# Experts stage of a four-layer kernel: the second batch's norm applied by GpSimd, four result tiles, routing one block earlier

## The chip, the cores and the metric

The kernel runs on one core of one Trainium2 chip. The metric is the device time of one launch in microseconds (us), the median of several runs. Engines are named as in the profile: PE (TensorE), DVE (VectorE), ACT (ScalarE), POOL (GpSimd), SP (SyncE, which issues DMAs). PE's clock has two levels, 2.4 and 1.2 GHz; the granted clock of a stretch is given as a share of the higher.

## The reference

Four sublayers on x of 2 batches x 1024 tokens x 256 features, each as `x = x + f(layernorm(x))`: a Mamba-2 block with an MLP, a gated MLP with table weights, causal attention (16 heads of 128), and a mixture of experts. Only the last matters here:

```python
logits = h @ router_weight.T + router_bias
top_vals, top_idx = jax.lax.top_k(logits, TOP_K)          # 2 of 8 experts
top_w = jax.nn.softmax(top_vals, axis=-1)
...
gate_up = jnp.einsum('th,ehj->etj', h, gate_up_proj) + gate_up_proj_bias[:, None, :]
gate, up = gate_up[..., ::2], gate_up[..., 1::2]          # clipped at 7
act = (up + 1.0) * gate * jax.nn.sigmoid(gate * ALPHA)
expert_out = jnp.einsum('eti,eih->eth', act, down_proj) + down_proj_bias[:, None, :]
out = jnp.einsum('te,eth->th', scores, expert_out)
```

Here h is the layer norm of x: (x - mean) / sqrt(var + 1e-5) over the 256 features of a token.

## The kernel before, in words

Everything is one program with an order written out by hand for each engine; engines meet through semaphores. Fp32 products are made of three passes over a high and a low part (lines 53 to 55). Attention works batch by batch; within a batch it goes over eight pairs of heads. The last pair of the second batch (the section `last`) is planned by events: at each chunk c of its 24, `moe(c)` adds what the table `MOE_AT["last"]` names, such as a third of an expert's weights to be split (`moe_weights`) or the first two blocks of the experts stage (`moe_open`).

The experts stage (`moe_stage`) does not multiply each token with all experts. Tokens are sorted by expert into slots: a batch has J = 23 blocks of 128 slots, each of one expert; two batches have N = 46 blocks. A token's normed row is **scattered** by GpSimd into its slot in DRAM (`r.scatter`, line 2187, an indirect DMA for each tile of 128 tokens and each of the two choices, so 16 for a batch, with a tagging of the rows, lines 2182 and 2183, ahead of each eight). SP loads the rows of a block back (line 2323). Then block n goes over the engines so:

- PE turns the rows (line 2372) and multiplies them with gate and up (`gate_up`, from line 2385 on); for the first eight blocks it also waits for the low parts of the next expert's weights (`weights.low`, GpSimd, line 2246; the high parts are ACT's, line 2239).
- DVE makes the low part of the rows of block n + 1 (`moe_xt_lo`, line 2408), then takes `moe_gate` and `moe_up` out of PSUM (lines 2597, 2598), makes `moe_th` (2600, after ACT's tanh) and `moe_hidden` (2604), and `moe_ht_lo` of the block before (2609). In this document **block n begins on DVE with the `moe_xt_lo` that it makes first**, so the profile shows a block's start as a row of line 2408.
- PE turns `moe_hidden` (2439) and multiplies it with the down weights (2447 on); ACT scales the result into one of YR = 3 tiles `moe_y` (line 2510), and **GpSimd stores it** with an indirect DMA (line 2529). ACT waits until the store of three blocks earlier has landed before it writes a tile again.

The second batch's norm and routing are done beside the blocks of the first batch, from the table LATE: entry n lists what follows block n on every engine. `stats` is the norm's statistics of a group of 512 tokens (DVE, four BN_STATS of line 155, four aggregations, then the root on GpSimd, line 174); `apply` writes the four normed tiles (DVE, line 205); `turn` transposes half a group (PE 2464, ACT 2494, DVE 2571); `rows`, `logits`, `first`, `second`, `ranks`, `blocks`, `place`, `weigh`, `experts` are the routing on PE and DVE; the eight `scatter` entries are two scatters each.

```python
LATE = {0: [("stats", 0)], 1: [("apply", 0), ("stats", 1)], 2: [("turn", 0), ("apply", 1)], 3: [("turn", 1)], 4: [("turn", 2)],
        5: [("turn", 3), ("rows", 0)], 6: [("rows", 1)], 7: [("logits", 0), ("first", 0)], 8: [("second", 0)],
        9: [("ranks", 0), ("blocks", 0)], 10: [("place", 0)], 11: [("weigh", 0), ("scatter", 0)],
        12: [("experts", 0), ("scatter", 1)], **{11 + m: [("scatter", m)] for m in range(2, 8)}}
```

GpSimd's own loop in block n: the low parts of an expert's weights (n = 2 to 5, for experts 4 to 7), the store of block n - 3, then the entry of LATE. The scatters wait for `r.placed`, which `place_rows` and `weigh` (line 2157) raise. The second batch's first block, 23, needs all 16 scatters landed.

## Time and profile before

| what | us |
| --- | --- |
| median of 3 runs (1829.34 to 1830.04) | 1829.86 |
| the profiled execution, its own time | 1826.51 |
| its span, first to last instruction | 1824.8 |
| busy: PE / DVE / ACT / POOL | 1590.1 / 1240.3 / 980.9 / 639.9 |
| mean granted clock of PE | 0.952 |

The experts stage is the last tenth: its first block's gate is at 1637.12 us of the span, its end is the end of the kernel. The profile was taken on one execution; durations and gaps of the rows below come from it. In a timeline a row is: start us, duration us, engine, line, operation, out<-in, shape, count, and in brackets how long the engine was idle before and who ended that.

### The profile page before, as it was taken

How to read it: one execution, taken by the hardware profiler on the slowest of the kernel's cores; microseconds unless marked ns; L12 is line 12 of the kernel's file. 1: busy time of each engine (PE TensorE's matmuls, PEld its weight loads, DVE VectorE, ACT ScalarE, POOL GpSimd, SP SyncE). 2: the span in 40 equal slices, each digit the busy share in tenths (PEclk: the TensorE clock that was granted, in tenths of full speed). 3: DMA queues.
4: the chain of work that ended last, by engine and by line, in shares of the span. 5: the costliest groups of instructions: out<-in, count | busy, mean ns of one | idle time of the engine just before them, and what ended most of it. 6: DMA issues, size and time to landing. Idle time of an engine off the chain costs nothing.

```text
span 1824.8 us, 30991 instructions
## 1 busy us (share of the span) xinstructions
PE 1590.1 (87%) x9354; PEld 1323.9 (73%) x9354; DVE 1240.3 (68%) x2789; ACT 980.9 (54%) x2093; POOL 639.9 (35%) x689
## 2 busy tenths in 40 slices
PE   3578778788999999999999998899999998888895
PEld 2345544577788878888888886688888887776684
DVE  6676564588875666666666666766666676768686
ACT  3355354344643366666657654557666665564453
POOL 5134335544333432232223221323232232555632
PEclk9789778899999999999999998999999999999998
DMA  4000001100010060000000000000000000133344
GB/s 111 1 1 1 1 1 47 58 18 12 7 21 1 19 151 13 24 23 23 0 23 23 6 13 28 1 25 25 23 18 5 23 23 6 47 110 100 110 141 133
DMA packets 78388, 64.60 MB, mean 35 GB/s; under 512 B 16656, under 2 KB 72704, under 8 KB 78288
## 3 DMA queue, kind: packets, MB, share of 16 engines
q1 hardware_dynamic: 74544, 53.08, 10.3%
q0 software_dynamic: 3744, 10.26, 1.6%
q8 instruction: 53, 0.87, 0.2%
q14 instruction: 47, 0.39, 0.1%
HBM read 44.89 MB, written 18.43 MB: 35 GB/s over the span
## 4 chain that ended last, share of the span: by engine, by line
PE 62%; DVE 19%; issue 6%; ACT 6%; DVEq 4%; POOL 2%; DMA 1%; SPq 0%; POOLq 0%; ACTq 0%
PE psum L53 10%; PE psum L54 9%; PE psum L55 9%; PE psum L1702 6%; PE psum L1715 3%; PE psum L1718 3%; PE psum L1716 3%; PE psum L1692 3%; PE psum L1694 3%; PE psum L1693 3%; DVE table_leaves L589 2%; DVE mamba_conv_sum L1127 2%; DVE mamba_mixed L1149 2%; DVE attn_probs L1823 1%; DVE gated_hidden L462 1%
## 5 line engine op out<-in xcount | busy, mean ns | idle before, releaser
L1900 POOL TENSOR_SCALAR attn_probs<-attn_probs,attn_inverse 128x128 f32<-128x128 f32 (+7 forms) x256 | 191.8, 749 | 514.9 <-DVE attn_inverse L1851 514.7
L1773 ACT ACTIVATE attn_probs<-attn_probs,attn_neg_max 128x128 f32<-128x128 f32 (+7 forms) x256 | 198.4, 775 | 147.9 <-DVE attn_neg_max L1823 146.6
L1768 ACT ACTIVATE attn_pt_hi<-psum 128x512 fp32r<-128x512 f32 (+3 forms) x384 | 184.7, 482 | 160.7 <-PE psum L1702 160.7
L1819 DVE TENSOR_TENSOR attn_pt_lo<-psum,attn_pt_hi 128x512 fp32r<-128x512 f32 (+3 forms) x384 | 211.7, 552 | 43.7 <-ACT attn_pt_hi L1768 41.0
L1702 PE MATMUL psum<-ident,attn_probs 128*128 128x128 f32 x1152 | 191.5, 275 | 22.3 <-DVE x_tok L1859 11.8
L1823 DVE CUSTOM_DVE_ANT_0 attn_probs<-psum,attn_mask 128x128 f32<-128x128 f32 (+7 forms) x256 | 192.5, 753 | 13.6 <-PE psum L1694 4.5
L1715 PE MATMUL psum<-attn_pt_hi,attn_v_hi 128*128 128x512 f32 (+3 forms) x384 | 160.4, 418 | 22.6 <-DVE attn_pt_lo L1819 12.1
L1702 PEld LDWEIGHTS psum<-ident,attn_probs 128*128 128x128 f32 x1152 | 141.3, 141 | 48.1 <-DVE attn_pt_lo L1819 13.2
L417 POOL TENSOR_TENSOR gated_h_lo<-gated_hidden,gated_h_hi 128x512 fp32r<-128x512 f32 x56 | 79.1, 1412 | 160.0 <-ACT gated_h_hi L402 160.0
L1692 PE MATMUL psum<-attn_k_hi,attn_q_hi 128*128 128x512 f32 (+3 forms) x384 | 131.9, 343 | 3.7 <-DVE attn_neg_max L1823 3.5
L1718 PE MATMUL psum<-attn_pt_hi,attn_v_lo 128*128 128x512 f32 (+3 forms) x384 | 134.2, 350 | 0.0
L1716 PE MATMUL psum<-attn_pt_lo,attn_v_hi 128*128 128x512 f32 (+3 forms) x384 | 133.6, 348 | 0.0
L1693 PE MATMUL psum<-attn_k_lo,attn_q_hi 128*128 128x512 f32 (+3 forms) x384 | 131.7, 343 | 0.0
L1694 PE MATMUL psum<-attn_k_hi,attn_q_lo 128*128 128x512 f32 (+3 forms) x384 | 131.6, 343 | 0.0
L1893 POOL TENSOR_TENSOR attn_qkv_lo<-attn_qkv_raw,attn_qkv_hi 128x512 fp32r<-128x512 f32 x45 | 58.0, 1291 | 152.0 <-ACT attn_qkv_hi L1748 152.0
L53 PE MATMUL psum<-act_hi,attn_qkv_hi 128*128 128x512 f32 x256 | 104.0, 406 | 4.9 <-POOL attn_qkv_lo L1893 2.2
L54 PE MATMUL psum<-act_lo,attn_qkv_hi 128*128 128x512 f32 x256 | 102.5, 401 | 0.0
L55 PE MATMUL psum<-act_hi,attn_qkv_lo 128*128 128x512 f32 x256 | 102.5, 400 | 0.0
L1715 PEld LDWEIGHTS psum<-attn_pt_hi,attn_v_hi 128*128 128x128 f32 x384 | 73.4, 191 | 32.2 <-DVE attn_pt_lo L1819 17.1
L402 ACT ACTIVATE gated_h_hi<-gated_hidden 128x512 fp32r<-128x512 f32 x56 | 35.3, 630 | 106.1 <-DVE gated_hidden L462 106.1
L1816 DVE SCALAR_TENSOR_TENSOR attn_q_lo<-psum,attn_bias,attn_q_hi 128x512 fp32r<-128x512 f32 x64 | 48.1, 751 | 59.8 <-ACT attn_q_hi L1766 58.7
L1816 DVE SCALAR_TENSOR_TENSOR attn_k_lo<-psum,attn_bias,attn_k_hi 128x512 fp32r<-128x512 f32 x64 | 47.9, 749 | 57.6 <-ACT attn_k_hi L1766 57.4
(380 smaller groups left out, 4740.5 us busy)
## 6 DMA issues: line engine op xcount, KB each, us to landing
moe_xrow<-moe_slots_x SPq DMA_DIRECT2D x46, 129.0 KB, 2.3
moe_slots_x<-attn_z_raw SPq DMA_DIRECT2D x4, 1032.0 KB, 13.4
attn_qkv_raw<-in_L_attn_W_Q_dram SPq DMA_DIRECT2D x32, 128.0 KB, 2.3
attn_qkv_raw<-in_L_attn_W_K_dram SPq DMA_DIRECT2D x32, 128.0 KB, 2.4
attn_qkv_raw<-in_L_attn_W_V_dram SPq DMA_DIRECT2D x32, 128.0 KB, 2.5
attn_wo_raw<-in_L_attn_W_O_dram SPq DMA_DIRECT2D x16, 256.0 KB, 3.2
moe_weights_raw<-_L_ffn_gate_up_proj_dram SPq DMA_DIRECT2D x8, 512.0 KB, 5.0
x_in<-_attn_hidden_states_dram SPq DMA_DIRECT2D x4, 512.0 KB, 5.4
```

The source lines that it names most:

```text
L53: pe.matmul(out, s_hi, m_hi, start=start, stop=False)
L54: pe.matmul(out, s_hi, m_lo, start=False, stop=False)
L55: return pe.matmul(out, s_lo, m_hi, start=False, stop=stop)
L1692: pe.matmul(view[:, at:end], q_hi, k_hi, start=True, stop=False)
L1702: last = pe.transpose(s.psum[:, work_bank(e), lq * P:(lq + 1) * P], probs_block(e, TG * e["g"] + lq), s.ident[:, :])
L1715: pe.matmul(s.psum[:, 7, at:], v_hi, p_hi[:, at:], start=j == 0, stop=False, skip_group_check=True)
L1716: pe.matmul(s.psum[:, 7, at:], v_hi, p_lo[:, at:], start=False, stop=False, skip_group_check=True)
L1718: pe.matmul(s.psum[:, 7, at:], v_lo, p_hi[:, at:], start=False, stop=j >= TG * e["g"], skip_group_check=True).then_inc(summed, 1)
L1773: act.activation(probs_view(e), probs_view(e), ACT.Exp, bias=stat(neg_max, e), scale=-1.0, accum_out=stat(sums, e)).then_inc(exp_done, 1)
L1819: dve.tensor_tensor(lo, work_view(e), hi.bitcast(F32), ALU.subtract).then_inc(work_done, 1)
L1823: dve.tensor_tensor_reduce(probs_view(e), score_view(e), mask[:, (QT - 1 - e["t"]) * P:], -SCORE_SCALE, -MASKED, ALU.add, ALU.min, stat(ne ...
L1900: pool.tensor_scalar(probs_view(e), probs_view(e), stat(inverse, e), 1.0, ALU.mult, ALU.mult).then_inc(probs_ready, 1)
```

## The change

Four parts.

1. The statistics of the second batch's first group (four tiles) are taken in the last attention pair, at chunk 22 (`moe_norm`), behind the last weights piece on GpSimd.
2. `apply` is no longer DVE's: GpSimd writes the four normed tiles of a group (`apply_rows_gpsimd`), behind the root that it makes itself; for the first group it waits until attention is done.
3. LATE has every later step one block earlier, the scatters too.
4. The ring `moe_y` has YR = 4 tiles, with YS = 3 store semaphores: ACT waits for the store of four blocks earlier, and GpSimd itself waits, ahead of the store of block n, until the store of block n - 3 has landed. In a block GpSimd's store now comes ahead of the weights' low parts.

```diff
+    def apply_rows_gpsimd(pool, i):
+        pool.drain()
+        pool.wait_ge(turned, KD * (first + min(i, GROUPS)))
+        m, r = moments[:, slot(i), :, :], root[:, slot(i), :]
+        for t in range(TG):
+            last = pool.tensor_scalar(rows_of(i, t), source[:, tile(i, t), :], m[:, t, 0:1], r[:, t:t + 1], ALU.subtract, ALU.mult)
+        last.then_inc(normed, 1)
...
+    MOE_AT["last"][22].append(("moe_norm", 0))
...
+            elif what == "moe_norm":
+                norm["stats"](dve, GROUPS + HALF + e["m"])
...
+            elif e["what"] == "moe_norm":
+                norm["roots"](pool, GROUPS + HALF + e["m"])
...
-    XR, XS, YR, OR = 10, 4, 3, 4
+    XR, XS, YR, YS, OR = 10, 4, 4, 3, 4
...
     def stored(n):
-        return y_stored[n % YR], 16 * (n // YR + 1)
+        return y_stored[n % YS], 16 * (n // YS + 1)
...
-    LATE = {0: [("stats", 0)], 1: [("apply", 0), ("stats", 1)], 2: [("turn", 0), ("apply", 1)], 3: [("turn", 1)], 4: [("turn", 2)],
...
+    LATE = {0: [("apply", 0), ("stats", 1)], 1: [("apply", 1), ("turn", 0)], 2: [("turn", 1)], 3: [("turn", 2)],
+            4: [("turn", 3), ("rows", 0)], 5: [("rows", 1)], 6: [("logits", 0), ("first", 0)], 7: [("second", 0)],
+            8: [("ranks", 0), ("blocks", 0)], 9: [("place", 0)], 10: [("weigh", 0), ("scatter", 0)],
+            11: [("experts", 0), ("scatter", 1)], **{10 + m: [("scatter", m)] for m in range(2, 8)}}
...
             pool.wait_ge(y_ready, n + 1)
+            if n >= YS:
+                pool.wait_ge(*stored(n - YS))
...
+            elif step == "apply":
+                if m == 0:
+                    pool.wait_ge(*attention["done"])
+                norm["apply_rows_gpsimd"](pool, GROUPS + HALF + m)
...
         for n in range(N):
+            if n >= 3:
+                store(n - 3)
             if FIRST <= n + FIRST_AHEAD < EXPERTS:
                 weights.low(pool, n + FIRST_AHEAD)
-            if n >= 3:
-                store(n - 3)
...
-            elif step == "apply":
-                norm["apply"](dve, group)
```

How the instructions move. DVE, from the last low part of the attention probabilities (`attn_pt_lo`) to the end of block 0, before:

```order
L1819 TENSOR_TENSOR attn_pt_lo<-psum,attn_pt_hi 128x128 [waits attn_work_hi]
L1855 TENSOR_TENSOR attn_z_lo<-attn_z_raw,attn_z_hi 128x512 [waits attn_z_hi]
L1859 TENSOR_TENSOR x_tok<-x_tok,psum 128x512 [waits attn_work_ready] x2
L2597 TENSOR_SCALAR moe_gate<-psum 128x256 [waits moe_products]
L2598 TENSOR_SCALAR moe_up<-psum 128x256
L2600 SCALAR_TENSOR_TENSOR moe_th<-moe_th,moe_gate 128x256 [waits moe_th_ready]
L2604 SCALAR_TENSOR_TENSOR moe_hidden<-moe_up,moe_th 128x256
L155 BN_STATS norm_stats<-x_tok 128x6 x4
L158 BN_AGGR norm_moments<-norm_stats 128x2 x4
L167 TENSOR_SCALAR norm_var<-norm_moments 128x4
```

and now:

```order
L1829 TENSOR_TENSOR attn_pt_lo<-psum,attn_pt_hi 128x128 [waits attn_work_hi]
L155 BN_STATS norm_stats<-x_tok 128x6 x4
L158 BN_AGGR norm_moments<-norm_stats 128x2 x4
L167 TENSOR_SCALAR norm_var<-norm_moments 128x4
L1867 TENSOR_TENSOR attn_z_lo<-attn_z_raw,attn_z_hi 128x512 [waits attn_z_hi]
L1871 TENSOR_TENSOR x_tok<-x_tok,psum 128x512 [waits attn_work_ready] x2
L2615 TENSOR_SCALAR moe_gate<-psum 128x256 [waits moe_products]
L2616 TENSOR_SCALAR moe_up<-psum 128x256
L2618 SCALAR_TENSOR_TENSOR moe_th<-moe_th,moe_gate 128x256 [waits moe_th_ready]
L2622 SCALAR_TENSOR_TENSOR moe_hidden<-moe_up,moe_th 128x256
```

The first statistics now stand between `attn_pt_lo` and `attn_z_lo`; those that follow `moe_hidden` of block 0 are the second group's, which stood in block 1.

GpSimd, from the last weights piece of attention to the store of block 0, before:

```order
L2246 TENSOR_TENSOR moe_weights<-moe_weights_raw,moe_weights 128x512 [waits moe_w_split_hi] x12
L174 TENSOR_TENSOR norm_root<-norm_var,minus_half 128x4 [waits norm_var_ready] x2
L2246 TENSOR_TENSOR moe_weights<-moe_weights_raw,moe_weights 128x1536 [waits moe_w_split_hi] x2
L2529 DMA moe_results<-moe_y,moe_xrow 2432x256 [waits moe_y_ready]
L2246 TENSOR_TENSOR moe_weights<-moe_weights_raw,moe_weights 128x1536 [waits moe_w_split_hi]
```

and now:

```order
L2260 TENSOR_TENSOR moe_weights<-moe_weights_raw,moe_weights 128x512 [waits moe_w_split_hi] x12
L174 TENSOR_TENSOR norm_root<-norm_var,minus_half 128x4 [waits norm_var_ready]
L223 TENSOR_SCALAR moe_rows<-x_tok,norm_moments,norm_root 128x256 [waits attn_work_done,norm_turned]
L223 TENSOR_SCALAR moe_rows<-x_tok,norm_moments,norm_root 128x256 x3
L174 TENSOR_TENSOR norm_root<-norm_var,minus_half 128x4 [waits norm_var_ready]
L223 TENSOR_SCALAR moe_rows<-x_tok,norm_moments,norm_root 128x256 [waits norm_turned]
L223 TENSOR_SCALAR moe_rows<-x_tok,norm_moments,norm_root 128x256 x3
L2260 TENSOR_TENSOR moe_weights<-moe_weights_raw,moe_weights 128x1536 [waits moe_w_split_hi]
L2545 DMA moe_results<-moe_y,moe_xrow 2432x256 [waits moe_y_ready]
L2260 TENSOR_TENSOR moe_weights<-moe_weights_raw,moe_weights 128x1536 [waits moe_w_split_hi]
```

Eight instructions of `apply` have come in ahead of the weights of expert 4, and a store now parts those of experts 4 and 5.

GpSimd, the end of the scatters, now (the stores carry a second wait; `moe_y_stored_0` to `_2` are the three semaphores of landed stores):

```order
L2201 DMA moe_slots_x<-moe_rows,moe_slot_i 2944x258 x2
L2545 DMA moe_results<-moe_y,moe_xrow 2432x256 [waits moe_y_stored_1,moe_y_ready]
L2201 DMA moe_slots_x<-moe_rows,moe_slot_i 2944x258 x2
L2545 DMA moe_results<-moe_y,moe_xrow 2432x256 [waits moe_y_stored_2,moe_y_ready]
L2201 DMA moe_slots_x<-moe_rows,moe_slot_i 2944x258 x2
L2545 DMA moe_results<-moe_y,moe_xrow 2432x256 [waits moe_y_stored_0,moe_y_ready]
```

Before, the same rows had the wait for `moe_y_ready` alone, and the last pair of scatters stood behind the store of block 15; now it stands behind that of block 14. There are seven stores between the first scatter and the last in both.

## Rows read from the trace of the kernel before

**Rows 1.** The chain in order of time: start us, duration us, what; end of the scatters.

```profile
1697.48 0.30 issue
...
1698.74 0.30 issue
...
1727.00 2.55 DMA moe_slots_x<-moe_rows,moe_slot_i
```

**Rows 2.** Timeline, PE: it takes up block 23's rows.

```profile
1731.75 0.44 PE L2372 MATMUL psum<-ident,moe_xrow 128*128 128x128 f32 x2 [2.19 <-DMA moe_xrow<-moe_slots_x]
```

**Rows 3.** Timeline, GpSimd: the tagging ahead of the first scatter.

```profile
1693.98 0.19 POOL L2182 COPY moe_rows<-moe_token_i 128x8 int32<-128x8 int32 x1 [3.91 <-DVE moe_weight L2157]
```

**Rows 4.** Timeline, DVE: block starts (L2408), norm steps, the weights of the tokens.

```profile
1637.12 0.42 DVE L2597 TENSOR_SCALAR moe_gate<-psum 128x256 f32<-128x256 f32 x1
...
1639.04 1.41 DVE L155 BATCH_NORM_STATS2 norm_stats<-x_tok 128x6 f32<-128x256 f32 x4
...
1641.05 0.42 DVE L2408 TENSOR_TENSOR moe_xt_lo<-psum,moe_xt_hi 128x256 fp32r<-128x256 f32 x1
...
1643.46 1.37 DVE L205 TENSOR_SCALAR moe_rows<-x_tok,norm_moments,norm_root 128x256 f32<-128x256 f32 x4
...
1646.94 0.42 DVE L2408 TENSOR_TENSOR moe_xt_lo<-psum,moe_xt_hi 128x256 fp32r<-128x256 f32 x1
...
1650.74 0.69 DVE L2571 TENSOR_TENSOR act_lo<-psum,act_hi 128x512 fp32r<-128x512 f32 x1 [1.31 <-ACT act_hi L2494]
1651.35 3.44 DVE L205 TENSOR_SCALAR moe_rows<-x_tok,norm_moments,norm_root 128x256 f32<-128x256 f32 x4
1654.71 0.41 DVE L2408 TENSOR_TENSOR moe_xt_lo<-psum,moe_xt_hi 128x256 fp32r<-128x256 f32 x1
...
1663.51 0.41 DVE L2408 TENSOR_TENSOR moe_xt_lo<-psum,moe_xt_hi 128x256 fp32r<-128x256 f32 x1
...
1672.99 0.40 DVE L2408 TENSOR_TENSOR moe_xt_lo<-psum,moe_xt_hi 128x256 fp32r<-128x256 f32 x1
...
1693.75 0.17 DVE L2157 TENSOR_TENSOR moe_weight<-moe_ratio,moe_weight 128x8 f32<-128x8 f32 x1
```

**Rows 5.** Timeline, DVE: the end of attention.

```profile
1629.80 0.28 DVE L1819 TENSOR_TENSOR attn_pt_lo<-psum,attn_pt_hi 128x128 fp32r<-128x128 f32 x1
1632.21 1.05 DVE L1855 TENSOR_TENSOR attn_z_lo<-attn_z_raw,attn_z_hi 128x512 fp32r<-128x512 f32 x1 [2.14 <-ACT attn_z_hi L1785]
```

**Rows 6.** Timeline, GpSimd: two steps of the experts' weights.

```profile
1630.19 2.53 POOL L2246 TENSOR_TENSOR moe_weights<-moe_weights_raw,moe_weights 128x512 fp32r<-128x512 f32 x2 [1.00 <-ACT moe_weights L2239]
...
1662.76 3.52 POOL L2246 TENSOR_TENSOR moe_weights<-moe_weights_raw,moe_weights 128x1536 fp32r<-128x1536 f32 x1
```

**Rows 7.** Timeline, DVE: `moe_th` of block 5.

```profile
1664.74 1.83 DVE L2600 SCALAR_TENSOR_TENSOR moe_th<-moe_th,moe_gate 128x256 f32<-128x256 f32 x1
```

**Rows 8.** Timeline, DVE and GpSimd: statistics of an earlier norm beside a GpSimd subtraction.

```profile
332.16 1.40 DVE L155 BATCH_NORM_STATS2 norm_mlp_stats<-u_tok 128x6 f32<-128x256 f32 x4
332.82 2.49 POOL L1228 TENSOR_TENSOR down_lo<-down_raw,down_hi 128x512 fp32r<-128x512 f32 x2
```

**Rows 9.** Timeline, GpSimd: root and `apply` of an earlier norm, on GpSimd.

```profile
451.51 1.02 POOL L174 TENSOR_TENSOR norm_mlp_root<-norm_mlp_var,minus_half 128x4 f32<-128x4 f32 x1 [1.98 <-DVE norm_mlp_var L165]
452.71 2.75 POOL L214 TENSOR_SCALAR norm_mlp_normal<-u_tok,norm_mlp_root 128x256 f32<-128x256 f32 x4 [0.19 <-issue]
```

**Rows 10.** Busy time: stretch, length, PE, PEld, DVE, ACT, POOL, PEclk, DMA share, GB/s.

```profile
1643.00:1645.00 2.00, 2.00 (x6) 1.54 (x6) 1.91 (x7) 0.09 (x1) 0.00 (x0) 0.50 1.06 342
```

**Rows 11.** Timeline, PE: one matmul of `gate_up` of blocks 2 and 3.

```profile
1642.26 0.63 PE L53 MATMUL psum<-moe_weights,moe_xt_hi 128*128 x1
...
1647.96 0.40 PE L53 MATMUL psum<-moe_weights,moe_xt_hi 128*128 x1
```

**Rows 12.** Tile `moe_results`, 1690 to 1735: who waited (us, times); landing.

```profile
  ACT moe_y L2510: 10.7, 8
...
DMA to landing us min/median/max: 2.4/2.4/3.4
```

More of the change, by code:

```diff
@@ L267, in ready @@
         return split_ready, KD * (first + i + 1)
-    return dict(stats=stats_step, roots=roots_step, apply=apply_step, apply_gpsimd=apply_gpsimd, turn=turn_step, high=high_step, low=low_step,
+    return dict(stats=stats_step, roots=roots_step, apply=apply_step, apply_gpsimd=apply_gpsimd, apply_rows_gpsimd=apply_rows_gpsimd, turn=turn_step, high=high_step, low=low_step,
                 turn_half=turn_half, high_half=high_half, low_half=low_half, ready=ready, rows_ready=rows_ready)
@@ L2275, in moe_stage @@
     row_loaded = [sem(f"row_loaded_{n}") for n in range(XS)]
-    y_stored = [sem(f"y_stored_{n}") for n in range(YR)]
+    y_stored = [sem(f"y_stored_{n}") for n in range(YS)]
     def stored(n):
-        return y_stored[n % YR], 16 * (n // YR + 1)
+        return y_stored[n % YS], 16 * (n // YS + 1)
     x_turned, x_hi, x_split, own_ready, products, bounded, th_ready, hidden_done = (
@@ L2290, in moe_stage @@
     X_BANK, G_BANK, H_BANK, Y_BANK, LATE_BANK = 0, 2, 4, 5, 6
-    LATE = {0: [("stats", 0)], 1: [("apply", 0), ("stats", 1)], 2: [("turn", 0), ("apply", 1)], 3: [("turn", 1)], 4: [("turn", 2)],
-            5: [("turn", 3), ("rows", 0)], 6: [("rows", 1)], 7: [("logits", 0), ("first", 0)], 8: [("second", 0)],
-            9: [("ranks", 0), ("blocks", 0)], 10: [("place", 0)], 11: [("weigh", 0), ("scatter", 0)],
-            12: [("experts", 0), ("scatter", 1)], **{11 + m: [("scatter", m)] for m in range(2, 8)}}
+    LATE = {0: [("apply", 0), ("stats", 1)], 1: [("apply", 1), ("turn", 0)], 2: [("turn", 1)], 3: [("turn", 2)],
+            4: [("turn", 3), ("rows", 0)], 5: [("rows", 1)], 6: [("logits", 0), ("first", 0)], 7: [("second", 0)],
+            8: [("ranks", 0), ("blocks", 0)], 9: [("place", 0)], 10: [("weigh", 0), ("scatter", 0)],
+            11: [("experts", 0), ("scatter", 1)], **{10 + m: [("scatter", m)] for m in range(2, 8)}}
     LATE_ORDER = ([("turn", n) for n in range(2 * HALF)] + [("rows", g) for g in range(HALF)] + [("logits", 0), ("ranks", 0)])
@@ L2326, in load_back @@
             if p == 0:
-                for n in range((b + 1) * J - YR, (b + 1) * J):
+                for n in range((b + 1) * J - YS, (b + 1) * J):
                     sp.wait_ge(*stored(n))
@@ L2527, in store @@
             pool.wait_ge(y_ready, n + 1)
+            if n >= YS:
+                pool.wait_ge(*stored(n - YS))
             at = xrow[:, n % XR, D:D + 1].bitcast(I32)
             pool.indirect_dma_start(r.results[b][:, :], bass.IndirectOffsetOnAxis(ap=at, axis=0), y[:, n % YR, :],
-                                    None).then_inc(y_stored[n % YR], 16)
+                                    None).then_inc(y_stored[n % YS], 16)
         def late(step, m):
```

## The prediction

> **What bounds the kernel now.** I read the page's chain first, then the chain in order of time for the last 130 us, then the timelines of GpSimd and DVE there. PE is busy 87% of the span, but not in the first half of the experts stage: there the chain runs through DVE and ACT, and from 1694 on through GpSimd. PE takes up the second batch's first rows at 1731.75, after 2.19 us idle [rows 2], and the chain leads from there straight back over the landing of the last scatter (issued at 1727.00) and a row of GpSimd DMA issues of 0.96 us with 0.30 between them [rows 1]. This row of issues starts with the tagging at 1693.98, for which GpSimd waited 3.91 us on DVE's `moe_weight` [rows 3]. So the time of block 23 is DVE's time for `weigh` plus 34 us of issues; nothing else sets it, and what follows it is 23 blocks that the change leaves alone. The question is how much earlier `moe_weight` is written, and whether the 34 us stay 34.
>
> Ahead of it DVE is nearly always busy. Its blocks 1, 2 and 3 start at 1641.05, 1646.94 and 1654.71, blocks 5 and 7 at 1663.51 and 1672.99, and `moe_weight` ends at 1693.92 [rows 4]. From the gate of block 0 (1637.12) that is 56.80 us.
>
> **First statistics.** In block 0 they take DVE from 1639.04 to 1641.05, 2.01 us [rows 4]. Their new place, between `attn_pt_lo` (done at 1630.08) and `attn_z_lo` (1632.21), is a hole of 2.14 us [rows 5]. And `attn_z_lo` takes 1.05 there because it really starts when GpSimd's weights step ends at 1632.72 [rows 5, 6]. So they cost nothing. If BN_STATS were held by GpSimd too, they would end 2.1 us later and push attention's end by as much; but four of them take 1.40 us with GpSimd at work beside them for most of that [rows 8].
>
> **Block by block**, new against old, from the gate of block 0:
> - Block 0: loses the first statistics, gets the second ones. 3.93, as before.
> - Block 1: loses `apply` and statistics, 1643.46 to 1646.94, 3.48 of its 5.89, and gets the low part of the first turn, 0.69 [rows 4]: 3.10.
> - Block 2: 7.77, less the second `apply` from 1651.35 to 1654.71, 3.36 [rows 4]: 4.41. What remains is ACT's chain (tanh, result, weights of an expert, turned rows), and the 1.31 that DVE waited for it stays.
> - Block 3: as the old blocks 3 and 4, which took 8.80 together: 4.40.
> - Blocks 4 and 5 do what 5 and 6 did: 1663.51 to 1672.99, 9.48.
> - Blocks 6 to 10 do what 7 to 11 did up to `moe_weight`, 1672.99 to 1693.92, 20.93. But block 6 has what 7 had not: GpSimd still works on expert 7. Before, `moe_th` of block 5 took 1.83, of which it stood until 1666.28, when GpSimd's step of 1662.76 ended [rows 6, 7], 1.5 us. I charge as much: 22.43.
>
> The sum is 47.75, 9.05 less than 56.80.
>
> **What GpSimd's `apply` costs.** The nearest row is an earlier norm's on GpSimd: 2.75 us for four tiles, 0.19 after its root of 1.02 [rows 9]. The first ends about 1640.1, when PE has just turned the hidden rows of block 0; the second about 1645.7, and is needed in block 3. GpSimd was idle in both stretches, and the weights of expert 4 come behind them, in block 2, whose ACT part has them after 1646. So their length is covered; were one 3 us longer, PE would stand at the turn with `gate_up` of block 2 behind it. What isn't covered is the hold: `moe_th` and `moe_hidden` of blocks 0 and 1 can each meet one of these steps. Between nothing and 0.7 us each (a tile's share of the 2.75); I take 0.9 for the four.
>
> The moved work itself gets longer: 2.75 us for four tiles on GpSimd against 1.37 on DVE where nothing held them [rows 4, 9], so 2 x 1.4 = 2.8 us for both groups. The Trainium skill ("GPSIMD Engine Reference", "Engine selection") speaks against such a move: it gives elementwise work on a tile to VectorE, GpSimd being about twice as slow with two inputs. The trace agrees that it is slower, and if GpSimd's time counted, the sum would come out 2.8 lower, about 1825.3; I go by the rows, in which GpSimd has nothing else to do there.
>
> **PE's clock.** Before, the granted clock was 0.50 at 1643 to 1645, the lower level, after PE had waited for DVE; a matmul of block 2's `gate_up` took 0.63 there and of block 3's 0.40 [rows 10, 11]. Block 2 now wants that product two us sooner. With seven matmuls, 7 x 0.23 = 1.6 at most; I take 0.5.
>
> **The store waits.** GpSimd passes seven stores between the scatters, each now behind a wait for the store three before. Stores there are 3.8 us apart, so that one was issued 11.4 us earlier, and it lands after 2.4 to 3.4 [rows 12]: every wait is met. A wait that is met costs little: the gap is 0.30 ahead of a scatter, which has none, and 0.30 ahead of a store, which has one [rows 1]. From nothing to 0.30 each; I take 0.05, 0.35 in all. The wait's other queue, the scatters behind it, sees no more.
>
> **The fourth tile** keeps the gain. The last scatters now stand behind the store of block 14, not 15. With three tiles ACT would write the results of blocks 18 and 19 only after the stores of 15 and 16, which now come after the scatters; with four it needs 14 and 15, the same distance from the last scatter as before. PE comes to block 23's rows with the same 2 us to spare.
>
> **Sum:** 9.05 - 0.9 - 0.5 - 0.35 = 7.3 us. The profiled execution's 1826.51 becomes 1819.2; the median stands 3.35 above it, and I move it by as much: 1829.86 - 7.3 = 1822.5 us.
>
> **The rivals.**
> - *PE and the weights' low parts become the bound* in blocks 2 to 6. For: GpSimd does a low part and a store per block, 3.52 + 0.96 and a gap of 0.30 [rows 1, 6], 4.8 us against blocks of 4.4 to 5.0; each low part comes no earlier in relation to its block. If PE were at its lower level in four of these blocks as well, 4 x 1.6 = 6.4 would be lost of the 7.3: about 1829.0. Against: PE's long idle stretch in block 2 goes. 10%.
> - *The blocks ahead of 23 are late.* The scatters end 7.3 us earlier but ACT's and PE's part doesn't keep up, as if the ring were still of three: one block of 3.8 us at GpSimd's pace is lost, 1829.86 - 3.5 = 1826.4. Against: ACT waited 10.7 us for stores there, in eight of the blocks [rows 12], and waits in that measure are time in hand. 7%.
> - *Slower: GpSimd's wait for landings holds the scatters.* Place: the seven stores between the scatters. It decides from the point where a store lands later than 11.4 us after its issue; each us beyond is spread over three stores, so it costs 7/3 = 2.3 us over the seven. To eat 7.3 and show as slower it needs 11, so a landing after 16.2 us: 1829.86 - 7.3 + 2.33 x 4.8 = 1833.8. Against: 3.4 us is the longest landing in this stretch [rows 12]. For: GpSimd had never waited for one, and the loads of a whole batch run beside. 4%.
> - *The change does not reach the chain*, since something that I took as covered (ACT's chain in blocks 2 to 5) takes all: 1829.9. 2%.
>
> **How the numbers follow.** The forecast has 77%. Its own range: with none of the small costs and no hold in block 6, 9.05 + 1.5 = 10.5 us less, 1819.3; with 2.8 for the holds, 1.6 for the clock, 2.1 for the waits and 1.0 more in block 6 (a second instruction held), 9.05 - 7.5 = 1.5 less, 1828.3. The second rival lies inside, so the range 1819.3 to 1828.3 leaves out the first, the third and the fourth, 16%. A measurement can tell 0.2%, 3.7 us, from no change: below 1826.2 is faster. Of the forecast's 77% I give 3% to its upper end beyond 1826.2, and of the second rival's 7% as much. Faster: 74% and 4%, 78%. Within: 3% and 3%, with the first and the fourth rival 10% and 2%, 18%. Slower: 4%.
>
> **What would show it.** `moe_weight` written some 48 to 50 us after the gate of block 0, not 56.8; four BN_STATS ahead of `attn_z_lo`, which ends where it did; no DVE `apply` in the stage; GpSimd's issues from tagging to last scatter still 34 us, with no row that waits for a landed store; PE at block 23's rows some 7 us earlier. I am wrong if `moe_th` or `gate_up` in blocks 2 to 6 wait longer than before, if ACT's waits for stores grow between the scatters, or if GpSimd shows gaps ahead of its stores.

## The result, and the profile after

| | us | runs |
| --- | --- | --- |
| before, median (lowest to highest) | 1829.6 (1826.48 to 1831.9) | 8 |
| after, median (lowest to highest) | 1824.86 (1821.27 to 1826.41) | 8 |
| ratio, 95% interval | 0.9975 (0.9964 to 0.9986) | |
| the profiled execution: before / after | 1826.51 / 1826.41 | |
| its span: before / after | 1824.8 / 1824.7 | |

The change is faster by 4.7 us, by the interval between 2.6 and 6.6; the forecast was 7.3. The two profiled executions show no difference in their totals, so they need an anchor. What comes ahead of the change is the same code, and yet the gate of block 0 comes 3.5 us later in the execution of after. It drifts by itself: over all the profiles of this study it lies between 1636.28 and 1641.66. So everything below is counted **from the gate of block 0** of its own execution (1637.12 before, 1640.63 after). This anchor hides nothing that the change does just ahead of it: from the start of the last `attn_pt_lo` to the gate 7.32 us pass before, 7.38 after, and 7.32 to 7.41 in all the kernels below.

| from block 0's gate, us | before | forecast | after |
| --- | --- | --- | --- |
| `moe_weight` written | 56.80 | 49.15 | 51.62 |
| PE takes up block 23's rows | 94.63 | 87.3 | 89.16 |
| PE takes up its last rows | 160.68 | | 156.81 |
| end of the span | 187.65 | 180.4 | 184.03 |

The forecast's 49.15 is its 47.75 with the 1.4 that it charged for holds and clock. In these two executions 5.2 us are won at `moe_weight`, 5.5 at block 23's rows, and 3.6 at the end.

The timeline of DVE, after. A row: start us, duration us, engine, line, operation, out<-in, shapes, count, and in brackets the idle time before it and its releaser.

```profile
1633.25 0.28 DVE L1829 TENSOR_TENSOR attn_pt_lo<-psum,attn_pt_hi 128x128 fp32r<-128x128 f32 x1
1633.62 1.41 DVE L155 BATCH_NORM_STATS2 norm_stats<-x_tok 128x6 f32<-128x256 f32 x4
...
1635.56 0.64 DVE L167 TENSOR_SCALAR norm_var<-norm_moments 128x4 f32<-128x4 f32 x1
1636.11 0.68 DVE L1867 TENSOR_TENSOR attn_z_lo<-attn_z_raw,attn_z_hi 128x512 fp32r<-128x512 f32 x1
...
1640.63 0.42 DVE L2615 TENSOR_SCALAR moe_gate<-psum 128x256 f32<-128x256 f32 x1
...
1644.77 0.42 DVE L2422 TENSOR_TENSOR moe_xt_lo<-psum,moe_xt_hi 128x256 fp32r<-128x256 f32 x1
...
1648.60 0.69 DVE L2589 TENSOR_TENSOR act_lo<-psum,act_hi 128x512 fp32r<-128x512 f32 x1 [1.35 <-ACT act_hi L2508]
...
1649.21 0.42 DVE L2422 TENSOR_TENSOR moe_xt_lo<-psum,moe_xt_hi 128x256 fp32r<-128x256 f32 x1
...
1651.31 0.42 DVE L2615 TENSOR_SCALAR moe_gate<-psum 128x256 f32<-128x256 f32 x1 [1.68 <-PE psum L55]
...
1655.84 0.42 DVE L2422 TENSOR_TENSOR moe_xt_lo<-psum,moe_xt_hi 128x256 fp32r<-128x256 f32 x1
...
1692.08 0.17 DVE L2171 TENSOR_TENSOR moe_weight<-moe_ratio,moe_weight 128x8 f32<-128x8 f32 x1
```

The first statistics fill the hole ahead of `attn_z_lo` [rows 5], which runs 0.68 where it took 1.05. DVE has no `apply` any more. Block 1 takes 4.44 us (from 1644.77 to 1649.21) instead of 3.10, and block 2 takes 6.63 instead of 4.41; these two alone lose 3.56 of the forecast (block 0 loses 0.2, and 1.4 had been charged). DVE stands 1.35 us for ACT in the one and 1.68 for PE in the other. The same stretch on GpSimd and on PE:

```profile
1636.28 1.42 POOL L174 TENSOR_TENSOR norm_root<-norm_var,minus_half 128x4 f32<-128x4 f32 x1
1641.60 5.09 POOL L223 TENSOR_SCALAR moe_rows<-x_tok,norm_moments,norm_root 128x256 f32<-128x256 f32 x4 [3.90 <-DVE x_tok L1871]
1646.66 1.15 POOL L174 TENSOR_TENSOR norm_root<-norm_var,minus_half 128x4 f32<-128x4 f32 x1
1648.01 4.83 POOL L223 TENSOR_SCALAR moe_rows<-x_tok,norm_moments,norm_root 128x256 f32<-128x256 f32 x4 [0.20 <-issue]
```

```profile
1646.74 1.11 PE L2478 MATMUL psum<-ident,moe_rows 128*128 128x128 f32 x4 [3.53 <-POOL moe_rows L223]
1647.65 0.63 PE L2386 MATMUL psum<-ident,moe_xrow 128*128 128x128 f32 x2
1647.94 0.78 PE L2399 MATMUL psum<-moe_bias,moe_own 128*128 128x512 f32 x1
1648.51 0.63 PE L53 MATMUL psum<-moe_weights,moe_xt_hi 128*128 x1
```

GpSimd's four tiles take 5.09 and 4.83 us, not 2.75. PE stands 3.53 us at the first turn, with `gate_up` of block 2 behind it, and then does that product at the lower clock: 0.63 for a matmul that takes 0.40 at the higher [rows 11]. The busy time of PE by stretches of that timeline (length, PE busy, PEclk, DMA share, GB/s):

```profile
1642.00:1644.00 2.00, 0.41 (x2) 1.00 0.80 288
1644.00:1646.00 2.00, 0.00 (x0) 0.79 1.05 377
1646.00:1648.00 2.00, 1.25 (x7) 0.50 1.07 355
```

The second place where time is lost lies behind block 23's rows. PE, before (whose first row is [rows 2]) and after: its last rows, and after's two first.

```profile
1797.80 0.38 PE L2372 MATMUL psum<-ident,moe_xrow 128*128 128x128 f32 x2
```

```profile
1729.79 0.44 PE L2386 MATMUL psum<-ident,moe_xrow 128*128 128x128 f32 x2 [2.25 <-DMA moe_xrow<-moe_slots_x]
1734.29 0.38 PE L2386 MATMUL psum<-ident,moe_xrow 128*128 128x128 f32 x2
...
1797.44 0.38 PE L2386 MATMUL psum<-ident,moe_xrow 128*128 128x128 f32 x2
```

From block 23's rows to the last rows PE needs 1797.80 - 1731.75 = 66.05 us before and 1797.44 - 1729.79 = 67.65 after. The 1.6 are the clock. Before, then after (length, then busy time of PE, PEld, DVE, ACT, POOL, then PEclk, DMA share, GB/s):

```profile
1731.00:1733.00 2.00, 1.25 (x7) 1.08 (x8) 0.79 (x2) 1.16 (x4) 1.70 (x2) 1.00 0.83 237
```

```profile
1731.00:1733.00 2.00, 2.00 (x7) 1.61 (x6) 0.20 (x2) 0.00 (x0) 1.23 (x2) 0.50 0.57 186
```

The stretch between is as forecast. The tagging and the last scatter on GpSimd, after:

```profile
1692.31 0.20 POOL L2196 COPY moe_rows<-moe_token_i 128x8 int32<-128x8 int32 x1 [3.92 <-DVE moe_weight L2171]
...
1724.95 1.11 POOL L2201 DMA_INDIRECT moe_slots_x<-moe_rows,moe_slot_i  x1 [0.31 <-DMA moe_results<-moe_y,moe_xrow]
```

From the one to the end of the other 33.75 us pass, where it was 34.0, and the gap ahead of every store is 0.30 as before. In five rows of this stretch the profile names a landed store as what ended the gap (as in the last row above); those gaps are 0.30 or 0.31 as well, so nothing was waited for.

### The profile page after: what moved, and what is told of

Read it like the earlier page. It is cut to its first block, busy times and chain, and to the rows that moved or that the text cites. A ratio compares the mean times of both kernels' runs of the same rounds, so it can differ in the third digit from the quotient of the medians.

```text
span 1824.7 us, 31033 instructions
## 1 busy us (share of the span) xinstructions
PE 1591.0 (87%) x9354; PEld 1326.0 (73%) x9354; DVE 1238.1 (68%) x2781; ACT 982.1 (54%) x2093; POOL 650.7 (36%) x697
## 4 chain that ended last, share of the span: by engine, by line
PE 59%; DVE 18%; issue 9%; ACT 6%; DVEq 3%; POOL 3%; DMA 2%; POOLq 0%; ACTq 0%; SPq 0%
PE psum L53 9%; PE psum L54 9%; PE psum L55 9%; PE psum L1712 6%; PE psum L1725 3%; PE psum L1728 3%; PE psum L1726 3%; PE psum L1702 3%; PE psum L1704 3%; PE psum L1703 3%; DVE table_leaves L598 2%; DVE mamba_conv_sum L1136 2%; POOL moe_results L2545 2%; DVE mamba_mixed L1158 2%; DVE attn_probs L1833 1%
```

## The experiments

Theory: GpSimd's `apply` ends 3 us too late, PE stands at the first turn with `gate_up` of block 2 behind it, and that takes back what is missing at `moe_weight`. Rivals: GpSimd's steps slow DVE down by holding it; the work costs its length wherever it is; the fourth tile or the store waits matter. Each kernel was timed beside runs of the kernel before, and its ratio is to those. The table has the times; "rows 23 to last" is PE's stretch from block 23's rows to its last rows.

| kernel | median, runs | before, beside it | ratio (95%) | `moe_weight` | block 23's rows | rows 23 to last |
| --- | --- | --- | --- | --- | --- | --- |
| the change again | 1824.72, 11 | 1828.30 | 0.9973 (0.9962 to 0.9985) | 51.59 | 88.87 | 67.65 |
| e1, one scalar | 1823.06, 5 | 1829.91 | 0.9958 (0.9944 to 0.9972) | 48.58 | 85.64 | 67.62 |
| e2, apply on DVE | 1823.25, 6 | 1829.91 | 0.9964 (0.9951 to 0.9977) | 50.23 | 88.19 | 67.64 |
| e3, first apply on DVE | 1821.50, 6 | 1829.91 | 0.9956 (0.9942 to 0.9970) | 50.63 | 87.90 | 66.05 |
| e8, early apply | 1822.45, 5 | 1829.91 | 0.9959 (0.9945 to 0.9973) | 48.62 | 85.93 | 67.63 |
| e10, turn later | 1820.37, 5 | 1828.30 | 0.9962 (0.9948 to 0.9976) | 49.66 | 86.98 | 66.17 |
| e7, statistics in block 0 | 1829.48, 11 | 1828.30 | 1.0003 (0.9994 to 1.0012) | 55.88 | 93.23 | 66.03 |
| e4, three tiles | 1821.98, 5 | 1828.30 | 0.9963 (0.9950 to 0.9977) | 51.50 | 90.75 | 65.99 |
| e6, ring alone | 1832.80, 12 | 1830.18 | 1.0013 (1.0004 to 1.0022) | 56.78 | 94.81 | 68.56 |
| e11, PE fed | 1824.80, 5 | 1830.18 | 0.9966 (0.9954 to 0.9979) | 51.59 | 89.00 | 66.09 |
| e12, early and fed | 1823.09, 5 | 1830.18 | 0.9953 (0.9940 to 0.9966) | 48.59 | 86.64 | 66.08 |
| e13, early, old ring | 1823.79, 5 | 1830.81 | 0.9957 (0.9943 to 0.9970) | 48.34 | 87.76 | 66.04 |

**The change again.** No edit.

> The changed kernel as it is, once more, beside the three others of this call, so that they are compared on one chip. From its earlier eight runs: 1824.9 us. In its profile: moe_weight ends 51.6 us after the gate of block 0, PE takes up block 23's rows 89.2 after it and stands 3.5 us at the first turn. If its earlier profile was only an unlucky execution, moe_weight would come at 48 to 50 instead, as the prediction had it.

The profile repeats the first to 0.1 us: 51.59, 88.87, PE stands 3.52 at the turn and has half the clock behind block 23's rows. Neither loss was an accident of one execution.

**e1, one scalar.**

```diff
-            last = pool.tensor_scalar(rows_of(i, t), source[:, tile(i, t), :], m[:, t, 0:1], r[:, t:t + 1], ALU.subtract, ALU.mult)
+            last = pool.tensor_scalar(rows_of(i, t), source[:, tile(i, t), :], r[:, t:t + 1], 1.0, ALU.mult, ALU.mult)
```

> GpSimd's apply here multiplies by the root alone (one per-partition scalar and the constant 1.0); the mean is left out of the second batch's normed rows. Theory A (the instruction with two per-partition scalars is itself slow on GpSimd, 1.20 to 1.22 us a tile, and PE stands at the first turn because of it): a tile takes about 0.5, the four 1.9 to 2.8; PE's 3.53 us wait at the first turn goes, moe_weight comes 48 to 49 us after the gate of block 0 (changed kernel: 51.6), the time 2.5 to 3.5 us under the changed kernel, about 1822. Theory B (DVE and GpSimd hold each other through the shared port, and that made the steps long): tiles stay at about 1.2 and nothing moves.

```profile
1642.38 2.24 POOL L223 TENSOR_SCALAR moe_rows<-x_tok,norm_root 128x256 f32<-128x256 f32 x4 [3.90 <-DVE x_tok L1871]
...
1646.87 2.13 POOL L223 TENSOR_SCALAR moe_rows<-x_tok,norm_root 128x256 f32<-128x256 f32 x4 [0.20 <-issue]
```

```profile
1644.68 0.66 PE L2478 MATMUL psum<-ident,moe_rows 128*128 128x128 f32 x4 [0.75 <-POOL moe_rows L223]
```

These are GpSimd and PE of e1. It leaves the mean out, so its output is no longer the layer norm; it is here for its times alone. With one of the two per-token scalars gone, the same four tiles take 2.24 us instead of 5.09, PE stands 0.75 instead of 3.53, and `moe_weight` comes 3.0 earlier, at 48.58, half a us ahead of the forecast's 49.15. Blocks 1 and 2 take 3.12 and 5.01 (forecast 3.10 and 4.41). So the prediction's block sums were right but for 0.6 in block 2, and the price of GpSimd's step was what failed.

**e2, both groups on DVE** (all else as in the change); **e3, the first on DVE, the second on GpSimd.**

```diff
             elif step == "apply":
-                if m == 0:
-                    pool.wait_ge(*attention["done"])
-                norm["apply_rows_gpsimd"](pool, GROUPS + HALF + m)
...
+            elif step == "apply":
+                norm["apply"](dve, group)
```

> Everything of the change but with both applies on DVE as before. Theory A: DVE carries 2 x 1.4 us more, but nobody waits for GpSimd: moe_weight 50 to 51 us after the gate of block 0, the time about 1 us under the changed kernel, 1823 to 1825; so moving apply to GpSimd gained nothing, the rest of the change did it all. Rival C (taking apply off DVE is what pays): 53 us or more and a time 1.5 to 3 us over the changed kernel, 1826.5 to 1828.

> The first group's apply on DVE in block 0, the second's on GpSimd in block 1, where PE needs it only in block 3. Theory A: block 0 gets 1.4 us longer, block 1 falls from 4.44 to about 3.2 and block 2 from 6.63 to about 4.5: moe_weight about 49.5 us after the gate of block 0, the time 2 us under the changed kernel, about 1823. Theory B: the second apply still holds DVE's instructions, no more than 0.5 us gained.

e2, DVE:

```profile
1639.42 1.38 DVE L205 TENSOR_SCALAR moe_rows<-x_tok,norm_moments,norm_root 128x256 f32<-128x256 f32 x4
...
1645.30 1.38 DVE L205 TENSOR_SCALAR moe_rows<-x_tok,norm_moments,norm_root 128x256 f32<-128x256 f32 x4
```

Doing both groups on DVE, the engine that sets the chain, is 1.4 us better than the change's GpSimd at `moe_weight` (50.23 against 51.62), not worse. Of before's 3.44 for the second group [rows 4] 1.38 is left. Before, its first tile took 2.47 of the 3.44 and ended at 1653.82, just behind this step of GpSimd:

```profile
1650.23 3.44 POOL L2246 TENSOR_TENSOR moe_weights<-moe_weights_raw,moe_weights 128x1536 fp32r<-128x1536 f32 x1 [2.11 <-ACT moe_weights L2239]
```

In e2 no weights step lies beside either group. So 2.0 of the 3.36 that the forecast credited for the second `apply` were such a hold, and not work. In e3 GpSimd does the second group in 4.91 without PE standing at a turn. It comes to 50.63 at `moe_weight`, where 49.5 was expected: block 0 is 5.22 long with DVE's own `apply` in it (e8: 3.95), and block 2 takes 5.90, not 4.5. PE also waits 1.32 us for the weights of expert 4, but that isn't this kernel's: e1, e2, e8 and the change wait 1.45 to 1.57 there.

**e8, GpSimd earlier.** The first `apply` waits for an earlier event of the last attention pair instead of its end. The tokens that it reads are ready by then: the statistics of the same tokens are done 4.4 us ahead of the gate.

```diff
-                    pool.wait_ge(*attention["done"])
+                    pool.wait_ge(*attention["tail"][1])
```

> GpSimd's first apply waits not for the end of attention but for the event of the last pair from which SP may load into this memory; so it starts behind its root, some 4 us earlier, with the same slow instruction. Theory A (only PE's wait for it costs): 5 us long as before, but done before PE comes to the turn; blocks 1 and 2 take about 3.1 and 4.5, moe_weight 48 to 48.5 us after the gate of block 0, the time 3 to 3.5 us under the changed kernel, 1821 to 1822. Theory B (the hold through the port costs): attn_z_lo or the last x_tok are held instead and attention ends 1 to 3 us later, nothing gained.

```profile
1637.56 5.01 POOL L223 TENSOR_SCALAR moe_rows<-x_tok,norm_moments,norm_root 128x256 f32<-128x256 f32 x4 [0.87 <-issue]
```

```profile
1642.62 0.66 PE L2478 MATMUL psum<-ident,moe_rows 128*128 128x128 f32 x4 [0.59 <-POOL moe_rows L223]
```

GpSimd's step is as long as in the change, only 3.0 us earlier against block 0's gate (-2.07 instead of 0.97), and the result is that of e1: 48.62. Attention isn't held up: `attn_z_lo` takes 0.68 us and lies where it lay (4.53 us ahead of the gate, 4.52 in the change). That tells the theory from the rival of held DVE instructions: the length costs next to nothing where PE doesn't wait for its end (two `moe_hidden` take 0.62 us instead of 0.43).

**e10, the turn one block later**, so that PE has `gate_up` of block 2 ahead of it.

```diff
-    LATE = {0: [("apply", 0), ("stats", 1)], 1: [("apply", 1), ("turn", 0)], 2: [("turn", 1)], 3: [("turn", 2)],
+    LATE = {0: [("apply", 0), ("stats", 1)], 1: [("apply", 1)], 2: [("turn", 0), ("turn", 1)], 3: [("turn", 2)],
```

> The changed kernel with the first turn one block later (blocks 1 to 3 do: apply 1; turns 0 and 1; turn 2), so PE has gate_up of block 2 ahead of it instead of behind. Theory A (the change gives back 2 to 3 us because PE stands at the turn while GpSimd's slow tiles end): PE issues gate_up of block 2 as soon as DVE has its low rows, no row of PE waits 3.5 us for moe_rows, blocks 0 to 2 together take 12.8 to 13.5 us instead of 15.5, moe_weight ends 48.8 to 49.8 after the gate: 1822.2 to 1823.2. Theory B (GpSimd's duration counts by itself, since DVE and ACT need its rows anyway, or DVE is held by its port use): the wait turns up at the turns in block 2, and the time stays within 0.7 us of the change.

Theory A, nearly to the number: from block 0's gate to block 3's 13.42 us pass (15.54 in the change), and `moe_weight` is at 49.66 (48.8 to 49.8 expected); the median came lower than expected, 1820.4. GpSimd's `apply` is untouched here. Five kernels that in different ways don't let PE stand (e1, e2, e3, e8, e10) thus give ratios of 0.9956 to 0.9964 where the change has 0.9973 and 0.9975. The medians don't prove the point: each interval overlaps that of the change, and e4 below has 0.9963 although PE stands at its first turn as in the change. It is the profiles that show the 3 us, up to `moe_weight`.

**e7, the first statistics back in block 0.**

```diff
-    MOE_AT["last"][22].append(("moe_norm", 0))
...
-    LATE = {0: [("apply", 0), ("stats", 1)], 1: [("apply", 1), ("turn", 0)], 2: [("turn", 1)], 3: [("turn", 2)],
+    LATE = {0: [("stats", 0), ("apply", 0), ("stats", 1)], 1: [("apply", 1), ("turn", 0)], 2: [("turn", 1)], 3: [("turn", 2)],
```

> The changed kernel with the first statistics back in block 0; GpSimd still applies the norm. Theory A (what the GpSimd steps wait for sets blocks 1 and 2): block 0 gets 2.0 us of statistics, GpSimd's root comes about 1.7 us after the gate of block 0 plus 2.0, and its four tiles of 1.22 end some 3 to 4 us later than in the change, so PE stands at the first turn that much longer and moe_weight ends 54 to 56 us after the gate instead of 51.6: 1827 to 1829. Theory B (the statistics of 2.0 us are paid once on DVE and GpSimd's lateness is hidden behind it): 53.6, so 1826.9. If their place in attention cost as much there as it saves here, moe_weight would be 2 to 4 us later after the gate and the whole time within 0.5 us of the change: 1824.9.

```profile
1649.82 1.11 PE L2477 MATMUL psum<-ident,moe_rows 128*128 128x128 f32 x4 [8.79 <-POOL moe_rows L223]
```

The whole gain is gone: 4.3 us at `moe_weight`, 4.8 in the median, ratio 1.0003. That is more than the 2.0 us of statistics, for GpSimd starts behind them and PE stands 8.79 us. So with `apply` on GpSimd the rest of the change brings nothing without this part; with it and with DVE's own `apply` (e2) the whole gain is there. No run has the first statistics moved and nothing else, or LATE one block earlier with both steps on DVE and the statistics in block 0, so what each is worth by itself isn't shown.

**e4, three tiles; e6, the ring alone** (on the kernel before: four tiles, three semaphores, GpSimd's waits).

```diff
-    XR, XS, YR, YS, OR = 10, 4, 4, 3, 4
+    XR, XS, YR, YS, OR = 10, 4, 3, 3, 4
```

> The changed kernel with three result tiles instead of four, nothing else. Theory A (the prediction's: the fourth tile keeps the gain, since with three ACT writes the results of blocks 18 and 19 only once the stores of 15 and 16 have landed, and those stand behind the last scatter): moe_weight and the last scatter stay where they are (51.6 and 85.4 us after block 0's gate), ACT waits for stores some 4 us longer in all, and PE comes late to block 23's rows by up to a block of 3.8 less the 2.25 it stands there, so 1.5 to 3.5 us slower than the change: 1826.5 to 1828.5. Theory B (the fourth tile does nothing; PE has its 2 us to spare either way): within 0.7 us of the change.

> The kernel before with only the last two items of the change: four result tiles, three store semaphores, and GpSimd's wait for the store three back. Theory A (the tiles and the wait are only what lets an earlier moe_weight be used, and cost or bring nothing by themselves): moe_weight 56.8 us after block 0's gate, tagging to last scatter 33.6 to 34.1 us, ACT's waits for stores 10.7 us less some 4, PE at block 23's rows at 94.6, the time within 1.5 us of before. Theory B (part of the change's gain comes from the fourth tile): 2 us or more faster than before. Theory C (the waits cost GpSimd its 0.30 at each of seven stores and more): the scatters take 36 us, the time 2 us slower.

PE at block 23's rows, e4 and then e6:

```profile
1731.10 0.38 PE L2386 MATMUL psum<-ident,moe_xrow 128*128 128x128 f32 x2
```

```profile
1734.75 0.69 PE L2372 MATMUL psum<-ident,moe_xrow 128*128 128x128 f32 x2 [3.63 <-DMA moe_xrow<-moe_slots_x]
```

e4 did what theory A said of the blocks: PE comes 1.9 us late. But it comes without having stood, keeps the full clock, and gets 1.66 back by its last rows (65.99 against 67.65); the span ends 183.49 after the gate, that of the change again 183.66. Its median, 1821.98, fits neither theory: A had 1826.5 or more, B the change's 1824.7 to within 0.7. The profile doesn't show where 2.7 us should come from. e6 is the mirror image: the fourth tile lets PE be done sooner, it stands 3.63 instead of 2.19, the rows come no earlier (94.81), and PE turns them at the lower clock (0.69 us for the two instructions, 0.44 before); to its last rows it needs 68.56 instead of 66.05. The median is 2.6 us above before. This is theory C's size with another cause, since the scatters took 34.3 us, not 36. No theory had it. The waits came in with the tile here, but the gap ahead of every store between the scatters is still 0.30.

**e11, PE fed** ahead of its wait for block 23's rows. The added products go to a free bank and are read by nobody.

```diff
         for n in range(N + 2):
+            if n == 22:
+                pe.wait_ge(late_taken, len(LATE_ORDER))
+                for _ in range(8):
+                    pe.matmul(s.psum[:, LATE_BANK, :], own[:, 21 % OR, :], r.bias[:, 0:GU], start=True, stop=True)
```

> The changed kernel with eight more matmuls of 128x512 on PE ahead of its wait for block 23's rows, into a PSUM bank that is free by then; their product is read by nobody, so this adds work and leaves the output as it is. Theory A (1.6 us of what the change saves is given back because PE, after standing 2.1 us there, gets half the clock for block 22's gate_up and down products): PE's idle time ahead of these rows falls below 0.6 us, the granted clock stays at 1.00 through 1730 to 1736, and from these rows to the last one PE takes up it is 66.0 us instead of 67.6; the time 1.6 us below the changed kernel's 1824.7 where all its executions pay it, 0.5 to 1.6 in the median. Theory B (the lower clock there does not count, since the stage is held by stores and loads): still 67.6 us, and the time 0 to 0.5 us slower for the added work. If the added matmuls delay the rows, PE's idle time is nought and its rows come later than 89.0 us after block 0's gate.

```profile
1730.15 0.44 PE L2386 MATMUL psum<-ident,moe_xrow 128*128 128x128 f32 x2 [0.24 <-DMA moe_xrow<-moe_slots_x]
...
1796.24 0.38 PE L2386 MATMUL psum<-ident,moe_xrow 128*128 128x128 f32 x2
```

```profile
1730.00:1732.00 2.00, 1.85 (x9) 1.00 0.65 211
1732.00:1734.00 2.00, 2.00 (x15) 1.00 0.70 187
```

In the profile theory A holds: idle time 0.24, clock 1.00, 66.09 us to the last rows. Of the 1.56 won there 0.7 reach the end (182.94 after the gate against 183.66), since what follows PE's last rows took 27.9 us instead of 27.1. The ratio is 0.9966 against 0.9973, too close to call.

**e12, early and fed; e13, early with the old ring** (e8 with three tiles and without GpSimd's waits).

> The last kernel with one more edit: GpSimd's first apply waits only for the half of the attention's last pair that it reads, as in the run in which it started early. If the two effects are separate and add up: moe_weight ends 48.6 us after block 0's gate, PE is at block 23's rows at 85.9 with full clock, and the whole is 3.0 us (the standing at the first turn) and 0.5 to 1.6 us (the clock) below the changed kernel's 1824.7: 1820.1 to 1821.2. If they do not add up (the earlier moe_weight is caught by something else, as ACT's wait for a result tile), 1822 to 1822.5, as with the early apply alone.

> The changed kernel with the early apply, but with the result tiles of before: three of them, and no wait of GpSimd for stores. Theory A (the fourth tile and the waits bring no time, since a PE that is done sooner only stands longer ahead of block 23's rows and then gets half the clock): moe_weight 48.6 us after block 0's gate, tagging to last scatter 33.6 to 34.0, PE takes up block 23's rows with less than 1 us of idle time and full clock, at 86 to 88 us, 66.0 us from there to its last rows instead of 67.6, and the ratio to before is that of the early apply alone, 0.9959, or up to 0.001 lower. Theory B (the prediction's: the fourth tile keeps the gain): PE comes to these rows 1.9 to 3.8 us late, at 88 to 90, and the time is some 2 us above that of the early apply, a ratio of 0.997.

e12 adds up as far as PE's last rows (152.7 us after the gate; e8 153.6, the change 156.8), though it takes up block 23's rows at 86.64, not 85.9. It doesn't add up to the end: 180.90 against e8's 180.97. Its ratio, 0.9953, is the lowest of the study and inseparable from e8's. What it had won went in the last block's down products, which ran at the lower clock, here in e12 and then in e8:

```profile
1804.12 0.42 PE L53 MATMUL psum<-moe_weights,moe_ht_hi 128*128 x1
```

```profile
1802.73 0.28 PE L53 MATMUL psum<-moe_weights,moe_ht_hi 128*128 x1
```

e13 shows the same result with part 4 of the change taken out but for the order of store and weights: no fourth tile, no wait on GpSimd, block 23's rows at 87.76 with no row of PE waiting for them, full clock, ratio 0.9957. PE takes these rows up 1.8 us later than in e8, and the span ends at 180.83 against 180.97. Theory B, the prediction's, wanted a ratio of 0.997, which is the upper end of the interval; it is the profile that decides against it.

## Why the prediction was right, and where it was wrong

The sign, the range and the chain held. Point by point:

- **What bounds the kernel**: right. Tagging waits 3.92 us for `moe_weight` as before, the issues take 33.75, and PE waits for their landing.
- **First statistics cost nothing**: right (`attn_z_lo` ends 3.8 us ahead of the gate, before 3.9), and with `apply` on GpSimd the gain hangs on it (e7: 4.3 us at `moe_weight`). They take 2.0 us; the other 2.3 are GpSimd's `apply` coming late behind them.
- **Block by block**: right where GpSimd's `apply` isn't in the way. Block 3 took 4.41 and blocks 4 and 5 took 9.11 (forecast 4.40 and 9.48), block 6 to `moe_weight` 22.89 (22.43). Of that, `moe_th` of block 6 took 2.05 where the old block 7's took 0.42: held for 1.6, and 1.5 was charged. e1, with the step as short as assumed, came to 48.58 (49.15).
- **What GpSimd's `apply` costs**: this step failed, and with it most of the missing 2.6 us. "The nearest row is an earlier norm's on GpSimd: 2.75 us for four tiles": that row has one input besides the data, `norm_mlp_root`; the added instruction has two, `norm_moments` and `norm_root`, and took 5.09 and 4.83. By 2.75 us the prediction had it end 3.0 after block 0's gate, so start 0.2 after it; it began 0.97 after it and ended at 6.1, where 2.3 of the 3.1 are the instruction's length. The prediction wrote down what follows from that ("were one 3 us longer, PE would stand at the turn with `gate_up` of block 2 behind it"), and exactly this happened; but it gave the case no price and no place in the range of its own. The price is 3.0 us at `moe_weight` (e1, e8). The second group's length, wrong by as much, shows no price. What was charged instead, 0.9 for DVE instructions that are held, measured 0.2: `moe_hidden` of block 0 took 0.62 us instead of 0.42.
- **The skill's rule.** DVE does four such tiles in 1.38 (e2), GpSimd in 4.8 to 5.1, 3.6 times as long. The Trainium skill ("GPSIMD Engine Reference", "Engine selection") has GpSimd about twice as slow with two inputs, and roughly at line rate with one. It doesn't say where one tile with two per-token scalars belongs; the runs are above both. Its advice against such a move holds for the change as it was planned (e2 is 1.4 better at `moe_weight`), but not for e8, where GpSimd starts early and is 1.6 better than e2 (48.62 against 50.23). What matters is not whether an engine is idle but who waits for its result. The 1825.3 that the prediction worked out by this rule lies close to the 1824.86 measured, but by luck: it counted 1.4 us for each group, and the runs show 3.0 for the first and none for the second.
- **PE's clock**: 0.5 was charged at block 2; there the seven matmuls did run at the lower level (what that cost isn't separated from the wait). What was missed is the second place, block 23, 1.6 us up to PE's last rows; in e11 0.7 of it reached the end.
- **The store waits**: right, every one met. They cost nothing, where 0.35 was charged: the gap ahead of a store stayed 0.30.
- **The fourth tile keeps the gain**: wrong. It does bring PE to block 23's rows one block further (e4), but this time is spent standing, and in the profiles the clock takes it back. e13 is as fast without it.
- **The rivals**: none took place as priced. Two things came near the first. A sign that the prediction had named occurred: `gate_up` of block 2 started 7.3 us after the gate instead of 4.6, behind the turn. And PE waited 1.53 us for the low parts of expert 4's weights ahead of block 4's `gate_up`, where before it had waited 3.92 for DVE; blocks 3 to 5 took 0.4 less than forecast all the same. ACT's waits for stores fell from 10.7 to 6.8 us, and no store between 1690 and 1735 landed later than 4.1 after its issue.

What stays open: why PE gets half the clock after standing 2.07 and 2.25 us (the change), 2.26 (e1), 2.15 (e2) and 2.11 (e8), but the full clock after 2.19 (before, e3), 1.73 (e10) and 1.70 (e7). The length of the wait alone doesn't sort them. Each kernel but the change has one profile, so it isn't shown either that all its executions come out of this wait alike. The end of the kernel behind PE's last rows takes between 26.6 and 28.2 us, by which e11 and e12 lost what they had won. Two parts of it differ: in e7, e10 and e12 the last block's products ran at the lower clock, and the last `moe_y` came 11.6 to 11.7 us after those rows instead of 10.8 to 10.9; and the last eight loads of results, from the first issue to the last landing, took 8.8 (e1) to 10.0 us (e6, e11; the change 9.3 and 9.4). Why these loads differ stays open.

## What to carry to other kernels

When work moves to an idle engine, price it by a row with the same operands, not only the same shape, and then look at the in-order queue of whoever reads the result: what stands behind that read is what a late result costs. If the price is uncertain, put another step ahead of the read, or let the moved work start as soon as its input is there and its target is free, and not at the end of the stage; here the first was worth 2.0 us and the second 3.0 at `moe_weight` (e10, e8). And in front of a wait that nobody can shorten, being ready sooner may cost: PE that stands longer can come out of it at half its clock.

## What the runs showed of the hardware

- GpSimd's subtract-and-multiply of 128x256 fp32 with two per-partition scalars took about 1.2 us a tile (5.09 and 4.83 for four, e8 5.01); with one, 0.53 to 0.56 (e1). DVE does the former in 0.35 (1.38 for four).
- The same wait has two prices. After about 2.1 us without work PE came out at 1.2 GHz in some kernels and at 2.4 in others, and the difference over the next products was 1.6 us (67.6 against 66.0 to the last rows), 2.5 in e6. Eight products nobody reads (e11) kept the clock up.
- A DVE instruction can be drawn out while GpSimd works: before, four tiles of `apply` took 3.44 beside a weights step of GpSimd [rows 4], the first of them 2.47; in e2, with no such step beside them, 1.38. Beside GpSimd's own `apply` most DVE instructions kept their length (four BN_STATS 1.41).
